# A graph network on one core: edges outside the ranges ranked, listed on chip and handled 128 at a time

## The chip, the cores and the metric

The kernel runs on one core of one Trainium2 chip. The metric is the device time of one execution in microseconds (us), less being better; where several runs are shown it is their median. The core has five engines with queues of their own: TensorE (PE, with PEld for the loading of its weights), VectorE (DVE), ScalarE (ACT), GpSimd (POOL) and SyncE (SP). SP only starts transfers; POOL and ACT start some too. Indirect transfers, which take their row numbers from a table, are all started by POOL.

## The reference, cut to what matters

Two layers over one graph of 6250 nodes with 512 features and 100000 edges, sorted by their destination. Before each layer there is a layer norm and a ReLU, and each layer's result is added to its input.

```python
# layer 0
agg = segment_sum(x[src], dst, num_segments=N)
neigh = agg * (1 / maximum(deg, 1))[:, None]
h = x @ W_self + b_self + neigh @ W_neigh
# then layer norm, PReLU, and + x
# layer 1, per edge
h = edge_feats                                  # 8 numbers an edge
for W in (W_mlp1, W_mlp2, W_mlp3): h = c * silu(h @ W / sqrt(W.shape[0]))
w1, w2, w3, w4 = split(h @ W_mlp4 / sqrt(HIDDEN), 4)
p1 = w1 * s0 * y0;   p2 = (w2 * s0) x y1;   p3 = w3 * s1 * y0;   p4 = w4 * (s1 . y1) / sqrt(3)
out = linear maps of segment_sum(those, receiver)
```

s0 and s1 are rows of the linearly mapped nodes at the edge's source, y0 and y1 the edge's four attributes. Destinations are drawn as 6250 times the square of a uniform number, so low nodes have many edges and high nodes few.

## The kernel before, in words

It is written engine by engine with semaphores by hand; nothing schedules it. Nodes are 49 tiles of 128. The 100000 edges are 196 groups of 512 edges (NG), each of 4 tiles of 128 (TJ); two groups make one of 98 windows (NW).

Stage A walks the 49 node tiles: layer norm, ReLU, the product with W_neigh into table0, and the residual to memory. Its step has a ring between DVE and ACT (L899 to L913). SP moves the data, POOL zeroes the sum table acc0 (L493 to L498). After the loop a chain of small DVE operations (L920 to L967) makes out of the sorted destinations where each group begins, which tiles stand how far from that, and which groups have edges outside the range; SP writes the resulting counts to memory as lists and reads them back.

Stage B walks the 196 groups. POOL gathers 4 x 128 rows of table0 by source (L508); PE sums them by a selection matrix into windows and runs the edge network, whose result `hidden` goes to memory; POOL adds a pair's sums into acc0 (L534). A pair's sums cover 128 nodes, and each tile of edges covers 32 from the start of its side. Stage C (DVE, beside B) makes layer 0's result tile by tile, and stage E the mapped table1, its barrier the second.

Stage D walks the groups again. PE's step, per group: the edge weights of the next group in two halves (L1300, `edge_weights`), between them for even groups the placing of the last window (L1350, `place_sums`) and for odd ones the output maps (L1368, `output_maps`), then the sums by selection (L1311 and L1321, `sum_sides`). DVE, per tile: one selection of 128x128 (L1077, `select_y`), then the products of weights and gathered rows (L1087, L1090). POOL gathers (L508) and adds the window to `out` (L524). SP loads indices and `hidden`, four groups ahead.

An edge whose destination lies outside the range of its window or side is not in those sums. Its group is *flagged*, and `general_pass` redoes every flagged group whole: all 512 edges are gathered again, and for each window that the group reaches there is one step of selection, sums and add. For B it stands ahead of the main loop, for D behind it. The numbers of flagged groups and their steps lie in `meta_row`.

## Time and profile before

| | us |
|---|---|
| median of 3 runs (3014.88 to 3021.76) | 3020.05 |
| the profiled execution | 3015.91 |
| its span | 3014.3 |
| stage A with the chain behind it | 0 to 248 |
| first gather of B | 250.54 |
| stages B and C | to 1432 |
| stage E | to 1532 |
| head of D, to the first steady group | 1532 to 1569 |
| D loop | to 2815 |
| D's general pass and the end | to 3014.3 |

The span is what the profiler saw; the execution is 1.6 us longer. The trace gives for each operation its start, its length, and how long its engine had been idle before and which work ended that idle time. Several operations of one kind in a row are one line, with their count and the time of all. An operation that overlaps the next one's start counts as busy until its end, so distances between starts tell more of a pace than lengths do.

### The profile page before, as it was taken

To read this page: it belongs to the slowest core of one execution; us is meant where nothing else is said; L and a number is where in the kernel's file an instruction comes from. 1 tells how busy PE (TensorE), PEld (TensorE's weight loads), DVE (VectorE), ACT (ScalarE), POOL (GpSimd) and SP (SyncE) were. 2 spreads that over 40 slices of the span, in tenths; PEclk is the share of its full clock that TensorE was granted. 3 is DMA by queue.
4 is the path that set the end of the run, shared out by engine and by line. 5 is a ranking of instruction groups with operands and counts; after the bars stand their busy time and mean duration, and the time that the engine had idled before them with its cause. 6 is when DMAs were issued, how large, how long until landed. Compare 5 with 4: busy or idle time off the path is not lost.

```text
span 3014.3 us, 67620 instructions
## 1 busy us (share of the span) xinstructions
PE 2705.8 (90%) x18336; PEld 1431.0 (47%) x18337; DVE 1940.7 (64%) x4640; ACT 1237.2 (41%) x3294; POOL 1836.4 (61%) x1891
## 2 busy tenths in 40 slices
PE   6992988898888888988859999999999999999886
PEld 3441444444444444444735555555555555555554
DVE  4552001223344567778349999999999999999443
ACT  3441666666666666665522222222222222222211
POOL 1113777777777777776036666666666666666222
PEclk9996999999999999989979999999999999999998
DMA  7773888998999999999357777777777787777332
GB/s 228 249 250 100 229 237 244 251 253 254 262 263 270 267 282 284 283 271 269 145 188 209 205 205 205 205 206 205 205 207 206 202 209 204 204 207 205 75 81 61
DMA packets 337670, 646.85 MB, mean 215 GB/s; under 512 B 101876, under 2 KB 158020, under 8 KB 337512
## 3 DMA queue, kind: packets, MB, share of 16 engines
q0 software_dynamic: 163600, 492.24, 60.6%
q1 hardware_dynamic: 107400, 112.08, 12.5%
q10 hardware_dynamic: 66640, 42.18, 4.5%
q8 instruction: 14, 0.23, 0.0%
q14 instruction: 16, 0.13, 0.0%
HBM read 500.72 MB, written 145.58 MB: 214 GB/s over the span
## 4 chain that ended last, share of the span: by engine, by line
PE 60%; issue 10%; POOL 9%; DMA 8%; ACT 5%; DVE 4%; ACTq 2%; POOLq 2%; DVEq 0%; SPq 0%
PE psum L1300 14%; PE psum L1321 8%; PE psum L1368 7%; PE psum L1311 7%; PE psum L1350 6%; DMA rows_alone<-table,src_idx 5%; POOL rows_alone L508 5%; PE psum L1214 4%; PE psum L1228 4%; POOL work L508 3%; PE psum L1185 3%; PE psum L1202 2%; PE psum L1276 1%; DVE stats L899 1%; PE psum L1339 1%
## 5 line engine op out<-in xcount | busy, mean ns | idle before, releaser
L508 POOL DMA_INDIRECT rows_alone<-table,src_idx x824 | 812.7, 986 | 533.3 <-issue 295.4
L508 POOL DMA_INDIRECT work<-table,src_idx x784 | 772.1, 985 | 320.8 <-issue 218.4
L1300 PE MATMUL psum<-big 64*128 64x512 f32 x1648 | 472.4, 648 | 31.7 <-DMA big<-hidden 18.7
L1090 DVE TENSOR_TENSOR big<-psum,rows_alone 128x768 f32<-128x768 f32 x432 | 409.2, 947 | 0.0
L1090 DVE TENSOR_TENSOR big<-psum,work 128x768 f32<-128x768 f32 x392 | 371.4, 947 | 0.0
L1228 PE MATMUL psum<-net 128*128 128x256 f32 (+1 forms) x1176 | 359.0, 426 | 3.0 <-ACT net L721 2.1
L1004 DVE TENSOR_SCALAR deg<-late 128x1 f32<-128x1 f32 x49 | 7.4, 150 | 524.6 <-DMA late<-acc 524.6
L1321 PE MATMUL psum<-big 128*32 128x256 f32 x4704 | 290.2, 380 | 0.0
L1077 DVE SCALAR_TENSOR_TENSOR big<-iota_n,big 128x128 f32<-128x128 f32 x784 | 270.3, 345 | 11.1 <-DMA big<-in_attr_cols 11.1
L835 ACT ACTIVATE big<-psum 128x128 f32<-128x128 f32 x109 | 30.3, 278 | 584.9 <-POOLq L523 538.1
L1228 PEld LDWEIGHTS psum<-net 128*128 128x128 f32 (+1 forms) x1176 | 195.8, 192 | 120.5 <-issue 104.5
L1368 PEld LDWEIGHTS psum<-big 128*128 128x128 f32 x1744 | 202.9, 191 | 89.1 <-issue 73.2
L1321 PEld LDWEIGHTS psum<-big 128*32 128x32 f32 x4704 | 153.1, 110 | 185.7 <-issue 118.5
L721 ACT ACTIVATE net<-psum 128x256 f32<-128x256 f32 x588 | 185.2, 371 | 116.9 <-PE psum L1228 114.2
L1368 PE MATMUL psum<-big 128*128 128x128 f32 x1744 | 223.6, 281 | 6.6 <-ACT big L830 6.5
L1087 DVE TENSOR_TENSOR big<-psum,rows_alone 128x256 f32<-128x256 f32 x432 | 181.6, 420 | 68.8 <-DMA rows_alone<-table,src_idx 43.3
L1202 PE MATMUL psum<-sums_sb,pick 128*128 128x512 f32 x392 | 221.7, 650 | 0.0
L685 ACT ACTIVATE apart<-iota_n,away_t 128x32 f32<-128x32 f32 x784 | 187.5, 310 | 79.3 <-issue 73.9
L1350 PEld LDWEIGHTS psum<-big 128*128 128x128 f32 x1568 | 182.4, 191 | 74.9 <-issue 74.9
L830 ACT ACTIVATE big<-psum 128x1024 f32<-128x1024 f32 x109 | 111.7, 1025 | 245.5 <-PE psum L1350 219.6
L1311 PE MATMUL psum<-big 128*32 128x512 f32 x1568 | 209.7, 607 | 0.0
L1350 PE MATMUL psum<-big 128*128 128x128 f32 x1568 | 201.0, 281 | 0.9 <-issue 0.9
(164 smaller groups left out, 3657.1 us busy)
## 6 DMA issues: line engine op xcount, KB each, us to landing
out<-big POOLq DMA_DIRECT2D x109, 256.0 KB, 4.2
big<-hidden SPq DMA_DIRECT2D x206, 128.0 KB, 2.0
acc<-work POOLq DMA_DIRECT2D x98, 256.5 KB
hidden<-net ACTq DMA_DIRECT2D x98, 256.0 KB
acc<-late POOLq DMA_DIRECT2D x53, 256.5 KB, 3.4
rows_alone<-table,src_idx POOLq DMA_INDIRECT x824, 3.6
late<-acc SPq DMA_DIRECT2D x49, 256.5 KB
work<-in_x SPq DMA_DIRECT2D x49, 256.0 KB, 3.3
```

Source lines behind the costliest of these rows:

```text
L508: nc.gpsimd.indirect_dma_start(rows[s][:, j * D:(j + 1) * D], None, table, bass.IndirectOffsetOnAxis(ap=src_idx[s][:, j:j + 1], axis=0)).t ...
L685: nc.scalar.activation(apart[:, a * SIDE:(a + 1) * SIDE], iota_n[:, 0:SIDE], ACT.Abs, bias=away_t[:, bass.ds(k * TJ + a, 1)])
L721: nc.scalar.activation(to, psum[:, 5 + n, 0:HALF], ACT.Silu, scale=scales[n]).then_inc(net_silu[n], 1)
L1077: nc.vector.scalar_tensor_tensor(to, iota_n[:, 0:n].unsqueeze(1).to_broadcast([P, 4, n]), rel_of, y.unsqueeze(2).to_broadcast([P, 4, n]), ...
L1090: nc.vector.tensor_tensor(u.rearrange("p (a m c) -> p a m c", a=2, m=4)[:, :, 1:4, :], w[:, 2 * MUL:].rearrange("p (a c) -> p a c", a=2).u ...
L1202: last = nc.tensor.matmul(psum[:, 3, :], pick[:, s, P:], sums_sb[:, s % 2, 0:D], start=not final, stop=final, skip_group_check=True)
L1228: nc.tensor.matmul(psum[:, 5 + n, 0:HALF], w, h, start=True, stop=True).then_inc(net_layer[n], 1)
L1300: nc.tensor.matmul(psum[:, 2 * i2 + a, :], h3_in[part, s, i2 * P:(i2 + 1) * P], w4_sb[part, :], start=True, stop=True).then_inc(x_.weights, 1)
L1311: done = nc.tensor.matmul(psum[side, 4, :], sel_y[:, b, 0, :], prod[:, b, 0:D], start=first, stop=final, skip_group_check=True)
L1321: done = nc.tensor.matmul(to, sel_y[:, b, 1 + m, :], u, start=first and m == 0, stop=final and m == 2, skip_group_check=True)
L1350: last = nc.tensor.matmul(psum[:, 6 + c // 4, (c % 4) * P:(c % 4 + 1) * P], sum_sb[:, c * P:(c + 1) * P], place[:, s2, :], start=True, sto ...
L1368: last = nc.tensor.matmul(psum[:, 6, m * MUL:(m + 1) * MUL], sumT_sb[:, at * P:(at + 1) * P], wout_sb[:, 2 * min(m, 1) + c, :], start=(c = ...
```

## The change

- **Ranking, on DVE in A.** Its steps 1 to 36 each have a piece of work inside (`chores`). They compute the places of nodes and tiles that the chain after the loop computed before, and what the head of D computed, and they also mark every edge outside its range and rank the marked ones with running sums, apart for B and for D. The metadata is stored at step 7 and loaded at step 9. SP loads x first and the destinations behind it, and zeroes acc0 in place of POOL.
- **Listing, on POOL.** Eight lists in memory, four for each stage, are filled with zeros at the start. For each flagged group POOL loads its number, copies its places and its edge numbers (128x4 each), and writes the numbers with 4 indirect writes, one per tile, and waits for them. Then `load_records` reads the first 128 numbers of each list and gathers those edges' records, a new input of 24 numbers an edge.
- **Leftovers.** The first 128 of a stage are handled as one tile: for B ahead of its loop (`leftover_b`), for D with its own little network, products, sums and maps (`leftover_d`). `more_leftovers` takes further ones, 128 at a time, if there are more.
- **The D loop.** PE runs both halves of the edge weights, and then the placing or the maps. DVE makes a group's selections with one comparison (for the next group, between its second and third tile) and one multiplication.
- **Loads.** Edge attributes, the last weights and the first indices of D are loaded ahead of the second barrier, B's first indices ahead of the first. The general passes are gone.

The diff, cut to its core:

```diff
-        def general_pass(eng, x, step):
-
-            more_at, before_at, units_at, list_at = (
-                (MORE, BEFORE, UNITS, LIST) if x is bx else (MORE_D, BEFORE_D, UNITS_D, LIST_D))
-            n_units = eng.value_load(meta_row[0:1, units_at:units_at + 1], min_val=0, max_val=NG)
-            with eng.If(n_units > 0):
-                with eng.Fori(0, n_units) as u:
-                    g = eng.value_load(meta_row[0:1, bass.ds(u + list_at, 1)], min_val=0, max_val=NG - 1)
-                    n_more = eng.value_load(meta_row[0:1, bass.ds(g + more_at, 1)], min_val=1, max_val=NT)
-                    before = eng.value_load(meta_row[0:1, bass.ds(g + before_at, 1)], min_val=0, max_val=NG * NT)
-                    with eng.Fori(0, n_more) as w:
-                        step(x, g, w, before + w)
...
+        def more_leftovers(eng, x, turn, n, step):
+
+            extra = eng.value_load(meta_row[0:1, EXTRA + n:EXTRA + n + 1], min_val=0, max_val=NG * TJ)
+            with eng.If(extra > 0):
+                with eng.Fori(0, extra) as i:
+                    eng.wait_ge(turn, i + 1)
+                    hold(eng)
+                    step(x, i + 1)
...
+                if isinstance(n, int) and n == 0:
+                    sp.dma_start(dst_r_i[:, :], dst_rows).then_inc(s_dst, 16)
...
+                    sp.dma_start(acc0[bass.ds((n - 2) * P, P), :], zero).then_inc(s_zero, 16)
...
+                if isinstance(n, int) and n == 7:
+                    store_meta()
+                if isinstance(n, int) and n == 9:
+                    load_meta()
...
-            for c in range(5):
-                sp.dma_start(lists[c, :, :], need_i[:, c:c + 1]).then_inc(s_need_out, 16)
...
+            sp.wait_ge(c_h2, NT)
...
+            sp.dma_start(attr, attr_cols).then_inc(s_attr, 16)
...
+            sp.wait_ge(bm.added, NW * 16)
             for s in range(D_SLOTS):
-                inputs_d(dm, s, s, s)
-            sp.dma_start(attr, attr_cols).then_inc(s_attr, 16)
+                idx_d(s, s)
+            barrier(sp, 2)
+
+            for s in range(D_SLOTS):
+                hidden_d(s, s)
...
+            for left in (*left_b, *left_d):
+                whole = left.rearrange("(p n) a -> p (n a)", p=P)
+                pool.dma_start(whole[:, 0:AW], zero.bitcast(I32)).then_inc(s_list_zero, 16)
+                pool.dma_start(whole[:, AW:], zero[:, 0:LIST_ROWS // P - AW].bitcast(I32)).then_inc(s_list_zero, 16)
...
+            pool.wait_ge(s_pos, 1)
+            for n, (left, pos, copied, filled) in enumerate(zip((left_b, left_d), (pos_b, pos_d), s_four, s_scattered)):
+                pos_i = pos.bitcast(I32)
+                n_units = pool.value_load(meta_row[0:1, UNITS + n:UNITS + n + 1], min_val=0, max_val=NG)
+                with pool.If(n_units > 0):
+                    with pool.Fori(0, n_units) as u:
+                        g = pool.value_load(meta_row[0:1, bass.ds(u + LIST + 2 * n * P, 1)], min_val=0, max_val=NG - 1)
+                        nc.gpsimd.tensor_copy(pos_4[:, :], pos_i[:, bass.ds(g * TJ, TJ)]).then_inc(copied, 1)
+                        nc.gpsimd.tensor_copy(id_4[:, :], ids_i[:, bass.ds(g * TJ, TJ)]).then_inc(copied, 1)
+                        pool.wait_ge(copied, (u + 1) * 2)
+                        hold(pool)
+                        for j in range(TJ):
+                            nc.gpsimd.indirect_dma_start(
+                                left[j], bass.IndirectOffsetOnAxis(ap=pos_4[:, j:j + 1], axis=0), id_4[:, j:j + 1], None
+                            ).then_inc(filled, 16)
+                        pool.wait_ge(filled, (u + 1) * TJ * 16)
+                        hold(pool)
+
+            def load_records(x_, left, row, rec, n, c):
+
+                for j in range(TJ):
+                    pool.dma_start(id_part[:, c, j:j + 1], left[j][bass.ds(row, P), :]).then_inc(x_.ids_in, 16)
+                pool.wait_ge(x_.ids_in, n * TJ * 16)
                 hold(pool)
-                pool.dma_start(acc0[bass.ds(t * P, P), :], zero).then_inc(s_zero, 16)
-            pool.dma_start(acc0[NP:WINDOW_ROWS, :], zero).then_inc(s_zero, 16)
-            pool.dma_start(out[NP:WINDOW_ROWS, :], zero[:, 0:D]).then_inc(s_zero, 16)
-            pool.wait_ge(s_zero, 16 * (WINDOW_ROWS // P + 1))
+                nc.gpsimd.tensor_tensor(id_half[:, c, :], id_part[:, c, 0:2], id_part[:, c, 2:4], ALU.add
+                                        ).then_inc(x_.id_made, 1)
+                pool.wait_ge(x_.id_made, n * 2 - 1)
+                hold(pool)
+                nc.gpsimd.tensor_tensor(id_x[:, c:c + 1], id_half[:, c, 0:1], id_half[:, c, 1:2], ALU.add
+                                        ).then_inc(x_.id_made, 1)
+                pool.wait_ge(x_.id_made, n * 2)
+                hold(pool)
+                nc.gpsimd.indirect_dma_start(rec[:, :], None, records,
+                                             bass.IndirectOffsetOnAxis(ap=id_x[:, c:c + 1], axis=0)).then_inc(x_.rec_in, 16)
+
+            load_records(bx, left_b, 0, rec_b, 1, 0)
+            load_records(dx, left_d, 0, rec_d, 1, 1)
+            pool.sem_inc(bl_turn, 1)
+            pool.sem_inc(dl_turn, 1)
+            pool.wait_ge(bx.rec_in, 16)
+            pool.wait_ge(dx.rec_in, 16)
...
-            def general_b(x_, g, w, k):
-                pool.wait_ge(x_.idx_in[0], (k + 1) * 16)
-                pool.wait_ge(x_.summed, (k + 1) * TJ)
-                hold(pool)
-                for j in range(TJ):
-                    nc.gpsimd.indirect_dma_start(
-                        rows[B_SLOTS - 1][:, j * D:(j + 1) * D], None, table0,
-                        bass.IndirectOffsetOnAxis(ap=src_idx_x[:, j:j + 1], axis=0)).then_inc(x_.rows_in[0], 16)
-                add_before(x_, acc0, stage_x, k, 1)
-                next_row(g, w)
-                pool.wait_ge(x_.added, (k + 1) * 16)
-                pool.sem_inc(x_.stage_free, 1)
...
+                    more_leftovers(pool, bl, bl_turn, 0, leftover_b)
+                    gather_leftover(bx, table0, rec_b, rows_xb, 1)
...
-            def general_d(x_, g, w, k):
-                pool.wait_ge(x_.idx_in[0], (k + 1) * 16)
-                for j in range(TJ):
-                    pool.wait_ge(x_.prod, k * TJ + j + 1)
-                    hold(pool)
-                    gather_tile(x_, table1, 0, j)
-                add_o_before(k)
-                next_row(g, w)
-            general_pass(pool, dx, general_d)
-            add_o_before(n_steps(pool, dx))
...
+                if n == 15:
+                    setup.link(nc.vector.tensor_tensor_scan(rank_e, far, far, 0.0, ALU.add, ALU.max))
+                if n == 16:
+                    setup.link(nc.vector.tensor_copy(rank_last[:, 0:1], rank_e[:, NG * TJ - 1:NG * TJ]))
+                    setup.link(nc.vector.tensor_tensor(pos_b, far, rank_e, ALU.mult))
...
+                if n == 31:
+                    leftover_places(1, pos_d)
+                    dve.sem_inc(s_pos, 1)
...
+            def matches(k):
+
+                nc.vector.tensor_tensor(match[:, :, :], iota_n[:, 0:SIDE].unsqueeze(1).to_broadcast([P, TJ, SIDE]),
+                                        rel[:, bass.ds(k * TJ, TJ)].unsqueeze(2).to_broadcast([P, TJ, SIDE]),
+                                        ALU.is_equal).then_inc(dm.match, 1)
+
+            def selections_y(k, s):
+
+                for a in range(SIDES):
+                    dve.wait_ge(dm.tile[a], k + 1)
+                dve.wait_ge(dm.match, k + 1)
                 nc.vector.tensor_tensor(
-                    u.rearrange("p (a m c) -> p a m c", a=2, m=4)[:, :, 1:4, :],
-                    w[:, 2 * MUL:].rearrange("p (a c) -> p a c", a=2).unsqueeze(2).to_broadcast([P, 2, 3, MUL]),
-                    row[:, MUL:].rearrange("p (m c) -> p m c", m=3).unsqueeze(1).to_broadcast([P, 2, 3, MUL]),
-                    ALU.mult).then_inc(x_.prod, 1)
-
-            def d_step(i, s, first=False):
+                    sel_y[:, s % 2 * TJ:s % 2 * TJ + TJ, :, :],
+                    match[:, :, :].unsqueeze(2).to_broadcast([P, TJ, 4, SIDE]),
+                    attr[:, bass.ds(k * TJ * 4, TJ * 4)].rearrange("p (j c) -> p j c", c=4).unsqueeze(3)
+                    .to_broadcast([P, TJ, 4, SIDE]), ALU.mult)
+
+            def d_step(i, s, first=False, last=False):
 
                 k = i * D_SLOTS + s
+                selections_y(k, s)
+                dve.wait_ge(dm.rows_in[s], (i + 1) * 16 * TJ)
                 for j in range(TJ):
-                    col = k * TJ + j
-                    dve.wait_ge(dm.tile[j], k + 1)
-                    select_y(sel_y[:, s % 2 * TJ + j, :, :], rel_d[:, bass.ds(col, 1)], attr[:, bass.ds(col * 4, 4)],
-                             SIDE)
-                    if j == 0:
-                        dve.wait_ge(dm.rows_in[s], (i + 1) * 16 * TJ)
                     products(dm, s, k, j)
+                    if j == 1 and not last:
+                        dve.wait_ge(dm.prod, k * TJ + 1 + TJ * dm.slots)
+                        matches(k + 1)
...
                     if known is None or known + 1 < NG:
                         edge_weights(dm, i1, s1, k + 1, i2)
-                    if i2 == 0 and (known is None or known >= 2):
-                        if s % 2 == 0:
-                            place_sums(dm, w - 1, 1 - s // 2)
-                        else:
-                            output_maps(dm, w - 1)
+                if known == 0:
+                    leftover_maps(dx, 1)
+                if known == 2:
+                    pe.wait_ge(dx.act, 7)
+                if known is None or known >= 2:
+                    if s % 2 == 0:
+                        place_sums(dm, w - 1, 1 - s // 2)
+                    else:
+                        output_maps(dm, w - 1)
                 sum_sides(dm, s, k, w, first=(s % 2 == 0), final=(s % 2 == 1))
```

`leftover_places` adds the lanes' offset to the ranks and sends unmarked edges to rows behind the list. What follows are instructions in the order of each engine's queue.

PE in the D loop before: two groups, an even one and an odd one. `big` holds weights, selections and products.

```order
L1300 MATMUL psum<-big 128x512 x2
L1350 MATMUL psum<-big 128x128 x8
L1300 MATMUL psum<-big 128x512 x2
L1311 MATMUL psum<-big 32x512 x4
L1321 MATMUL psum<-big 32x2x128 x8
L1321 MATMUL psum<-big 32x256 x4
L1300 MATMUL psum<-big 128x512 x2
L1368 MATMUL psum<-big 128x128 x8
L1300 MATMUL psum<-big 128x512 x2
L1311 MATMUL psum<-big 32x512 x4
L1321 MATMUL psum<-big 32x2x128 x8
L1321 MATMUL psum<-big 32x256 x4
```

The same two groups of PE after; L1519 is the edge weights, L1552 the placing, L1493 the maps, L1530 and L1540 the sums.

```order
L1519 MATMUL psum<-late,big 128x512 x4
L1552 MATMUL psum<-big 128x128 x8
L1530 MATMUL psum<-big 32x512 x4
L1540 MATMUL psum<-big 32x2x128 x8
L1540 MATMUL psum<-big 32x256 x4
L1519 MATMUL psum<-late,big 128x512 x4
L1493 MATMUL psum<-late,big 128x128 x8
L1530 MATMUL psum<-big 32x512 x4
L1540 MATMUL psum<-big 32x2x128 x8
L1540 MATMUL psum<-big 32x256 x4
```

The placing or the maps stood between the halves of the edge weights, and now stand behind both.

POOL ahead of B's loop before, from the zeroing of acc0 in a loop to the redone group.

```order
L496 DMA acc<-late 128x513
L493 REGISTER_ALU
L493 COMPARE_AND_BRANCH
L497 DMA acc<-late 128x513
L498 DMA out<-late 128x512
L508 DMA rows_alone<-table,src_idx 128x512 x8
L508 DMA work<-table,src_idx 128x512 x4
```

POOL after, one turn of the loop over flagged groups for B's lists; a second loop for D's is like it.

```order
L532 ISA
L533 TENSOR_LOAD meta_row
L533 ISA x2
L534 ISA
L534 COPY pos<-late 128x4
L535 ISA
L535 COPY id<-net 128x4
L536 ISA
L539 DMA left_b<-id,pos 100736x1 x4
L542 ISA
L532 REGISTER_ALU
L532 COMPARE_AND_BRANCH
```

And what follows those loops on POOL: the record loads for B and for D, ahead of the first barrier.

```order
L548 DMA id_part<-left_b 128x1 x4
L551 TENSOR_TENSOR id_half<-id_part 128x2
L555 TENSOR_TENSOR id_x<-id_half 128x1
L559 DMA rec_b<-in_records,id_x 128x24
L548 DMA id_part<-left_d 128x1 x4
L551 TENSOR_TENSOR id_half<-id_part 128x2
L555 TENSOR_TENSOR id_x<-id_half 128x1
L559 DMA rec_d<-in_records,id_x 128x24
```

The gathers of B stood right behind the zeroing; now they stand behind the loops over flagged groups and both record loads.

## Rows read from the trace of the kernel before

**Rows 1.** The page's busy times: share of the span, instructions.

```profile
PE 2705.8 (90%) x18336; PEld 1431.0 (47%) x18337; DVE 1940.7 (64%) x4640; ACT 1237.2 (41%) x3294; POOL 1836.4 (61%) x1891
```

**Rows 2.** Stretches: length, busy us of PE, PEld, DVE, ACT, POOL; clock, DMA share, GB/s.

```profile
250.00:1430.00 1180.00, 1009.76 (x5528) 499.32 (x5528) 498.35 (x1582) 738.79 (x2455) 894.62 (x893) 0.92 0.90 255
...
1432.00:1532.00 100.00, 78.27 (x576) 69.31 (x574) 25.62 (x83) 57.46 (x96) 0.00 (x0) 0.98 0.38 143
...
1569.00:2815.00 1246.00, 1243.95 (x10913) 662.52 (x10912) 1186.35 (x2426) 302.40 (x488) 840.79 (x864) 1.00 0.78 203
```

**Rows 3.** Timeline of POOL, B's start: start, length, operation, [idle before].

```profile
250.54 1.04 POOL L508 DMA_INDIRECT rows_alone<-table,src_idx  x1 [25.04 <-DMA src_idx<-in_src_g]
...
266.11 0.95 POOL L562 DMA_INDIRECT work<-table,src_idx_x  x1 [0.30 <-issue]
...
298.07 1.06 POOL L508 DMA_INDIRECT work<-table,src_idx  x1 [9.35 <-PE psum L1172]
...
313.73 0.98 POOL L534 DMA_DIRECT2D acc<-work  x1 [4.64 <-PE psum L1193]
```

**Rows 4.** Timeline of POOL, last regular add, general pass, last add.

```profile
2818.48 0.86 POOL L524 DMA_DIRECT2D out<-big  x1 [7.52 <-ACT big L836]
2822.84 1.07 POOL L508 DMA_INDIRECT rows_alone<-table,src_idx  x1 [3.50 <-issue]
...
3004.11 0.89 POOL L552 DMA_DIRECT2D out<-big  x1 [20.84 <-ACT big L836]
```

**Rows 5.** Transfers by kind: count, KB each, median us to landing.

```profile
out<-big POOLq DMA_DIRECT2D x109, 256.0 KB, 4.2
...
rows_alone<-table,src_idx POOLq DMA_INDIRECT x824, 3.6
...
lists<-need_i SPq DMA_DIRECT2D x5, 0.5 KB, 6.4
```

**Rows 6.** Timeline of PE in the D loop.

```profile
2205.65 1.13 PE L1300 MATMUL psum<-big 64*128 64x512 f32 x4
2206.71 2.05 PE L1368 MATMUL psum<-big 128*128 128x128 f32 x16
2208.69 1.13 PE L1300 MATMUL psum<-big 64*128 64x512 f32 x4
2209.75 1.06 PE L1311 MATMUL psum<-big 128*32 128x512 f32 x8
2210.63 1.48 PE L1321 MATMUL psum<-big 128*32 128x256 f32 x24
2212.04 1.13 PE L1300 MATMUL psum<-big 64*128 64x512 f32 x4
```

**Rows 7.** Timeline of PE at the D loop's first steady group.

```profile
1568.75 1.99 PE L1300 MATMUL psum<-big 64*128 64x512 f32 x8
1570.67 1.07 PE L1311 MATMUL psum<-big 128*32 128x512 f32 x8
```

**Rows 8.** Timeline of DVE in the D loop.

```profile
2200.42 0.42 DVE L1087 TENSOR_TENSOR big<-psum,rows_alone 128x256 f32<-128x256 f32 x1 [0.34 <-PE psum L1300]
...
2201.62 0.34 DVE L1077 SCALAR_TENSOR_TENSOR big<-iota_n,big 128x128 f32<-128x128 f32 x1
2201.88 0.42 DVE L1087 TENSOR_TENSOR big<-psum,rows_alone 128x256 f32<-128x256 f32 x1
```

**Rows 9.** Groups by line and shape: count, busy us, mean ns, idle before.

```profile
L1077 DVE SCALAR_TENSOR_TENSOR big<-iota_n,rel_w,big 128x512 f32<-128x512 f32 x40 | 27.4, 747 | 1.7 <-DVE rel_w L1125 1.7
```

**Rows 10.** Timeline, head of D: first load, first gather.

```profile
1532.34 0.34 SPq L445 DMA_DIRECT2D big<-in_dst_cols  x1
...
1546.72 1.06 POOL L508 DMA_INDIRECT rows_alone<-table,src_idx  x1 [117.20 <-DMA src_idx<-in_src_g]
```

**Rows 11.** Timeline of DVE in A.

```profile
105.56 0.43 DVE L908 COPY big<-work 128x512 f32 x1 [1.48 <-ACT work L652]
...
223.49 0.43 DVE L908 COPY big<-work 128x512 f32 x1 [1.48 <-ACT work L652]
```

More of the change, by code:

```diff
@@ L877, in _ @@
[L877 to L883 removed]
+            by_tile = "p (u a) -> p u a"
@@ new lines, in leftover_places, with kill_pads @@
+            def leftover_places(n, pos):
+                setup.link(nc.vector.tensor_scalar(rank_e, pos, 0.0, shift_e[:, n:n + 1], ALU.is_gt, ALU.mult))
+                setup.link(nc.vector.scalar_tensor_tensor(pos.bitcast(I32), pos, lane_cap[:, :], rank_e,
+                                                          ALU.add, ALU.add))
+            def kill_pads(rel_t):
+                for t, col in DEAD_TILES:
+                    part = max(0, N_EDGES - t * P)
+                    for p0 in range(part, P, 32) if part else (0,):
+                        setup.link(nc.vector.memset(rel_t[p0:p0 + 32 if part else P, col:col + 1], DEAD))
@@ new lines, in leftover_sums @@
+            def leftover_sums(x_, n):
+                pe.wait_ge(x_.dve, (n - 1) * X_LAST_D + X_PROD)
+                nc.tensor.matmul(psum[:, 4, :], sel_x[:, 0, :], prod_x[:, 0:D], start=True, stop=True)
+                for m in range(3):
+                    to = psum[:, 5, :].rearrange("p (c v) -> p c v", c=4)[:, m::3 - m, :]
+                    u = prod_x[:, D:].rearrange("p (c v) -> p c v", c=4)[:, 0::1 + m, :][:, 0:2, :]
+                    last = nc.tensor.matmul(to, sel_x[:, 1 + m, :], u, start=(m == 0), stop=(m == 2),
+                                            skip_group_check=True)
+                last.then_inc(x_.pe, 1)
```

783 lines of the change are left out of this document (440 added, 343 removed).

## The prediction, made before the changed kernel was run

> **What bounds the kernel now.** I began with the page's head: PE is busy 2705.8 us, 90% of the span, and POOL 1836.4 [rows 1]. Such an average says little of a program with stages, so next I took the busy times by stage [rows 2]. In B (250 to 1430 us) POOL is busy 894.62 of 1180 us, and each of its gathers shows 0.95 us and 0.30 us ahead of it with no releaser but issue [rows 3]. That is 1.25 us a gather, and with the adds between them POOL is full: work of POOL that leaves the start of B, or comes to it, counts one for one. In the D loop (1569 to 2815) PE is busy 1243.95 of 1246 us: PE bounds it. What follows, from 2815 to the end, is the general pass of D, where one unit at a time goes through gather, products, sums, maps and add, and nothing overlaps [rows 4]. So I cost the change in four places: that tail, the D loop, the head of D, and what lies ahead of B's main stream.
>
> **The tail goes.** POOL issues the last regular add (L524) at 2818.48 and the last add of the general pass (L552) at 3004.11 [rows 4]; what comes after the one came after the other. There are 109 steps of output maps in D, 98 windows and 11 more [rows 5]: ten redone windows and the last flush. In the changed kernel this pass is not there; the edges out of range, which I count from the reference's index draw as 9 for B and 110 for D, fit one pass of 128 each, placed ahead of the loops. Gain: 3004.11 - 2818.48 = **185.6 us**. Nothing hides it today and nothing replaces it there.
>
> **The D loop.** Its period is 6.39 us a group: L1300 starts at 2205.65, and the same place of the next group is 2212.04 [rows 6]. In it PE runs edge weights (L1300, x4, 1.06 us to the next), maps or placing (L1368, 1.98), edge weights again (1.06), and the sums (L1311 0.88, L1321 1.41). These have three shapes on the array: 64*128, 128*128 and 128*32. Before, the shape changes four times a group; afterwards the two halves of the edge weights stand together and it changes three times. What a change of shape costs is to be read at one place, where D begins and no maps stand between: eight L1300 in a row start at 1568.75 and L1311 at 1570.67, so 1.92 us for what takes 2 x 1.06 = 2.12 in the loop [rows 7]. I take **0.20 us** a group; maps followed by sums in place of maps followed by edge weights is not shown, so the price has bounds of 0 (that switch costs what was saved) and 0.25. 195 groups x 0.20 = **39 us** (0 to 49).
>
> The Trainium skill, "TensorEngine Tiling (Array Packing)", section "Key Properties", says that a change of tiling mode, other than a change of tile, drains the engine. That rule points the same way as the pair of rows, and speaks against the rival below in which the period stays; it gives no duration, and the sum needs none from it.
>
> This gain is only there if DVE keeps up. DVE spends 1.46 us on a tile (L1087 at 2200.42 and 2201.88), of which the selection L1077 is 0.26 (2201.62 to 2201.88), and has 0.34 us of waiting for PE at the first tile [rows 8]. So today it needs 4 x 1.46 = 5.84 a group, and 0.1 more for placing, an estimate. In its place come one multiplication of 128x512 and one comparison of 128x128 per group. The nearest row is L1077 at 128x512 in the general pass, 747 ns of busy time [rows 9]; the comparison I put at the 0.26 of the 128x128 form. 4 x 1.20 + 0.75 + 0.26 + 0.1 = 5.9 us, under 6.19. The new multiplication must wait for the sums of the group two before (it needs their buffer), which end when PE's group begins; from there 0.75 + 4 x 1.20 + 0.26 + 0.1 = 5.9 again, and PE wants the last of those products 1.0 us into its next group, at 6.19 + 1.0. That is 1.3 us of room. POOL needs 4 x 1.25 and half an add of some 1.2, 5.6 a group. So PE still sets the period, with less room than before. DVE's saving of 0.03 a group is worth nothing by itself.
>
> **The head of D.** From the first load (1532.34) to the first steady group (1568.75) it takes 36.4 us; the first gather only starts at 1546.72, behind a chain of loads and DVE work [rows 10], and now loads and index work are done before, under E, where DVE is busy 25.62 of 100 us and POOL not at all [rows 2]. That takes away about 12 of the 14.4 us. Back come the leftovers: records, a network of three layers, selection, products, sums and maps of one tile, one after the other, partly beside the first gathers. I estimate 4 us of it outside cover: **8 us** gained, between 4 (eight uncovered) and 14 (none).
>
> **Ahead of B.** Before, the first gather starts at 250.54; the redone unit fills POOL from 266.11 to 298.07, 32.0 us; and the first add waits 4.64 us for PE at 313.73 [rows 3]. So the stream behaves as if it had begun at 250.54 + 32.0 + 4.6 = 287.1. After, POOL must list the leftovers first. It can begin when DVE has ranked them, in step 31 of A. L908 stands at 105.56 in step 20 and at 223.49 in step 48, 4.21 a step, and waits 1.48 of it for ACT [rows 11]; that wait takes most of the new DVE work, a few us overflow. Step 31 is at 223.49 - 17 x 4.21 = 152. Then come ten flagged units (one for B, nine for D), one after the other since each waits for its landing. No row shows an indirect write of 4-byte elements, so I bound a unit. Issues: three spacings of 1.25 until the fourth starts, 3.75. Landing: 3.6 like an indirect gather, or 6.4 like the writes of need_i into lists, which are 4-byte elements too [rows 5]. Register loads, two small copies and their wait: between 0.6 and the 3.5 that stand at 2822.84 as issue alone ahead of a general step [rows 4]. That makes 8 to 14 us; I take 11, since the copies are certain and nothing else writes at random there. 110 us for ten. Two record loads follow, each four issues (5.0), a landing (3.6) and an indirect one (1.25), 20 us, and 3 to the first gather: 152 + 110 + 20 + 3 = 285. **Gain 2 us**, between 32 (units of 8) and -28 (units of 14). A itself ends under this, so DVE's chain after the loop, the writing of lists, and the zeroing moved to SP cost nothing while the listing is the longer; with units of 8 it still is.
>
> Here the Trainium skill speaks against the change: "DMA: Bandwidth & Descriptors", section "Specifications", says that transfers under 512 B make the DMA engine read, modify and write. The 4-byte row of 6.4 us against 3.6 agrees in direction; with it as the landing the unit is near the upper bound, and the sum would lose some 25 us.
>
> **Sum.** 185.6 + 39 + 8 + 2 = 234.6. The profiled execution took 3015.9 us, 1.6 beyond its span, so 2781.3; the median of the runs, 3020.05, lies 4.1 above it, so the forecast is **2785**.
>
> **Rivals.** (1) The period of D stays 6.39, because the switch from maps to sums costs what is saved, or because DVE binds: 2785 + 39 = 2824. For it: DVE is already within 0.34 us of PE. Against: the pair of rows at 1568.75 [rows 7]. (2) Listing is far slower: a unit takes 20 us, if each write waits behind the loads and stores of A; 90 us more, 2875. Against: the 6.4 us of the 4-byte row [rows 5] would have to become 13 or more. (3) Slower than before, by the same place taken to its end: B's gathers queue behind POOL's listing, and ten units must cost 234.6 us more, so one must take 11 + 23.5 = 34.5 us, at 40 us the time is 3075. It decides from a landing of some 27 us, four times that row. (4) The change doesn't do what it says: should more than 128 edges be listed for a loop, extra passes run before it, each with load, gather, add and wait, some 30 us with three landings and the network; one makes 2815.
>
> **How the numbers follow.** Chances: the forecast 0.62, (1) 0.20, (2) 0.10, (3) 0.03, (4) 0.05. The range takes the bounds of the terms, the two large ones at their ends: low 3020 - (185.6 + 49 + 14 + 32) = 2739, high 3020 - (185.6 + 0 + 8 - 28) = 2854. All ends together are unlikely, so 2745 to 2850; (2) and (3) and a part of the tails stay out. About 0.2%, 6 us, is what a measurement of this kernel can tell from no change. Faster 0.96; the same 0.01; slower 0.03.
>
> **What would show it.** In the changed profile: no stretch of slow PE and POOL after the last regular add; four indirect writes to B's lists and 36 to D's, with their spacing a unit; the first gather of B near 285; edge weights as x8 in a row in D and a period near 6.2, with DVE waiting; the first steady group of D some 28 us after the loads. I am wrong if the period stays 6.4, if the units are long, or if the lists hold over 128.

## The result and the profile after

The changed kernel takes 2893.89 us, the median of 4 runs (2890.10 to 2896.83), where the kernel before took 3017.47 in the runs beside it. The ratio is 0.959, with a 95% interval of 0.9569 to 0.9611. So it is faster, as forecast, but the time lies 109 us above the forecast of 2785 and outside the range.

The page's busy times after, to be read beside [rows 1]:

```profile
PE 2557.0 (88%) x17687; PEld 1368.9 (47%) x17687; DVE 1826.9 (63%) x4147; ACT 1212.7 (42%) x3246; POOL 1821.9 (63%) x1878
```

The span is 2890.2 us, 124.1 less than before. Marks that both traces have tell where the 124.1 come from. Each line is the stretch from the mark above to its own; for B before, the general pass and the wait of 4.6 us are put ahead of its first gather, as in the prediction.

| mark that ends the stretch | before | after | gained | forecast |
|---|---|---|---|---|
| first gather of B, by the prediction's count | 287.1 | 392.6 | -105.5 | 2 |
| last add of B | 1141.5 | 1145.2 | -3.7 | 0 |
| first load of D, behind E | 103.7 | 107.0 | -3.3 | 0 |
| last regular add of D | 1286.1 | 1236.9 | 49.3 | 47 |
| end | 195.8 | 8.6 | 187.3 | 185.6 |

The two last lines are as forecast. Here is the last add of D on POOL after, which stands 8.6 us ahead of the end where [rows 4] has 185.6 us of general pass behind its first row:

```profile
2881.64 0.85 POOL L623 DMA_DIRECT2D out<-big  x1 [7.50 <-ACT big L895]
```

PE in the D loop after, to be read beside [rows 6]. L1519 is the edge weights, L1493 the maps, L1530 and L1540 the sums:

```profile
2201.04 1.99 PE L1519 MATMUL psum<-late,big 64*128 64x512 f32 x8
2202.96 2.05 PE L1493 MATMUL psum<-late,big 128*128 128x128 f32 x16
2204.94 1.07 PE L1530 MATMUL psum<-big 128*32 128x512 f32 x8
2205.82 1.48 PE L1540 MATMUL psum<-big 128*32 128x256 f32 x24
2207.23 1.99 PE L1519 MATMUL psum<-late,big 64*128 64x512 f32 x8
```

From 2201.04 to 2207.23 there are 6.19 us, where [rows 6] has 6.39. The eight edge weights take 1.92 to the maps, the number of [rows 7], and the maps 1.98 to the sums, as they took to the edge weights before. DVE beside it, the multiplication and the comparison that took the place of L1077:

```profile
2201.59 0.69 DVE L1261 TENSOR_TENSOR big<-match,late 128x512 f32<-128x512 f32 x1 [0.30 <-PE psum L1540]
...
2204.61 0.28 DVE L1252 TENSOR_TENSOR match<-iota_n,rel 128x128 f32<-128x128 f32 x1
```

They cost 0.69 and 0.28 us, near the 0.75 and 0.26 of the prediction, and DVE waits 0.30 us for PE at the start of the group. So PE sets the period still.

The loss is ahead of B. The end of DVE's ranking, and POOL after: the first and the last write of the first listed unit, the first of the second unit, a unit near the end, the record loads behind the last unit, and the first gather of B:

```profile
161.25 1.04 DVE L972 SCALAR_TENSOR_TENSOR late<-late,lane_cap,net 128x784 int32<-128x784 f32 x1
...
165.95 1.07 POOL L539 DMA_INDIRECT left_b<-id,pos  x1 [0.92 <-POOL id L535]
...
170.30 0.98 POOL L539 DMA_INDIRECT left_b<-id,pos  x1 [0.30 <-issue]
...
190.51 1.15 POOL L539 DMA_INDIRECT left_d<-id,pos  x1 [0.84 <-POOL id L535]
...
341.93 0.98 POOL L539 DMA_INDIRECT left_d<-id,pos  x1 [0.82 <-POOL id L535]
...
345.75 0.97 POOL L539 DMA_INDIRECT left_d<-id,pos  x1 [0.30 <-issue]
356.29 0.19 POOL L534 COPY pos<-late 128x4 int32 x1 [9.57 <-issue]
...
357.42 0.98 POOL L539 DMA_INDIRECT left_d<-id,pos  x1 [0.82 <-POOL id L535]
...
370.36 2.23 POOL L548 DMA_DIRECT2D id_part<-left_b  x4 [8.14 <-DMA left_d<-id,pos]
...
392.56 0.97 POOL L574 DMA_INDIRECT late<-table,rec_b  x1 [9.15 <-issue]
```

DVE is through with the ranking at 162.3, where the prediction had 152. The first write starts at 165.95, behind register loads and copies, and the listing is over at 370.36. That is 20.4 us a unit for ten, where I had 11. The first unit takes 190.51 - 165.95 = 24.6 us, and one of the last ones 357.42 - 341.93 = 15.5. Most of it stands between the fourth write and what follows: 9.57 us of idle time at 356.29, with the next unit's register loads in it, and behind the last unit 8.14 us which the profile puts down to the landing. So of the 107.6 us by which the first gather is later than the forecast of 285, the late start is 10.3, the listing 98 (208.1 in place of 110), and the two record loads, 22.2 in place of 23, take 0.8 off. The transfers by kind show the landing directly, to be read beside the 3.6 and the 6.4 of [rows 5]:

```profile
left_d<-id,pos POOLq DMA_INDIRECT x36, 9.2
...
left_b<-id,pos POOLq DMA_INDIRECT x4, 13.3
```

And A suffers with it. Stretches of the changed kernel, columns as in [rows 2]:

```profile
150.00:250.00 100.00, 68.70 (x168) 31.61 (x168) 40.84 (x110) 29.75 (x56) 18.62 (x25) 0.85 0.92 144
250.00:300.00 50.00, 30.36 (x72) 14.09 (x72) 13.41 (x36) 12.73 (x24) 8.94 (x12) 0.80 0.84 122
300.00:350.00 50.00, 6.75 (x9) 2.52 (x8) 1.12 (x2) 2.28 (x4) 12.57 (x18) 0.56 0.28 45
350.00:400.00 50.00, 2.84 (x6) 1.43 (x6) 2.63 (x12) 2.54 (x10) 17.10 (x26) 0.50 0.10 25
1620.00:2870.00 1250.00, 1236.76 (x11072) 699.85 (x11070) 1146.73 (x2073) 317.75 (x514) 872.12 (x882) 0.99 0.78 209
```

A's loop, which was over at 224 before, runs to about 305 us. Between 150 and 250 us the DMA engines are busy 92% of the time and move 144 GB/s; from 300 to 400 us PE has nearly nothing to do and waits at the barrier for POOL. In the lines by group DVE's L1092 waits 59.3 us in A for x to land, where the same operation waited 6.8 us before.

### The profile page after: what moved, and what is told of

Its sections match the earlier page's. It is cut to its first block, busy times and chain, and to the rows that moved or that the text cites. A ratio compares the mean times of both kernels' runs of the same rounds, so it can differ in the third digit from the quotient of the medians.

```text
span 2890.2 us, 63710 instructions
## 1 busy us (share of the span) xinstructions
PE 2557.0 (88%) x17687; PEld 1368.9 (47%) x17687; DVE 1826.9 (63%) x4147; ACT 1212.7 (42%) x3246; POOL 1821.9 (63%) x1878
## 4 chain that ended last, share of the span: by engine, by line
PE 61%; DMA 12%; issue 8%; DVE 6%; POOL 6%; ACT 4%; ACTq 2%; POOLq 1%; DVEq 0%; SPq 0%
PE psum L1519 13%; PE psum L1540 9%; PE psum L1493 7%; PE psum L1552 7%; PE psum L1530 7%; PE psum L1390 5%; PE psum L1376 4%; DMA left_d<-id,pos 4%; PE psum L1347 4%; PE psum L1364 3%; DMA rows_alone<-table,src_idx 2%; POOL rows_alone L607 2%; POOL work L607 2%; PE psum L1438 1%; DMA work<-in_x 1%
## 5 line engine op out<-in xcount | busy, mean ns | idle before, releaser
L607 POOL DMA_INDIRECT work<-table,src_idx x784 | 782.0, 997 | 284.6 <-issue 226.7
L607 POOL DMA_INDIRECT rows_alone<-table,src_idx x784 | 772.9, 986 | 289.7 <-issue 224.1
L1519 PE MATMUL psum<-late,big 64*128 64x512 f32 x1568 | 392.3, 617 | 0.1
L1390 PE MATMUL psum<-net 128*128 128x256 f32 (+1 forms) x1176 | 372.9, 440 | 1.7 <-ACT net L778 1.0
L1234 DVE TENSOR_TENSOR big<-psum,rows_alone 128x768 f32<-128x768 f32 x392 | 370.7, 946 | 0.0
L1540 PE MATMUL psum<-big 128*32 128x256 f32 x4704 | 289.7, 379 | 0.0
L1540 PEld LDWEIGHTS psum<-big 128*32 128x32 f32 x4704 | 152.9, 110 | 184.6 <-issue 117.3
L1493 PEld LDWEIGHTS psum<-late,big 128*128 128x128 f32 x1584 | 184.3, 191 | 75.2 <-issue 73.2
L1519 PEld LDWEIGHTS psum<-late,big 64*128 64x128 f32 x1568 | 135.6, 186 | 174.3 <-issue 172.6
L1552 PEld LDWEIGHTS psum<-big 128*128 128x128 f32 x1568 | 182.4, 191 | 74.9 <-issue 74.9
L1530 PE MATMUL psum<-big 128*32 128x512 f32 x1568 | 208.8, 605 | 0.0
L1493 PE MATMUL psum<-late,big 128*128 128x128 f32 x1584 | 203.1, 281 | 1.1 <-ACT big L910 1.1
L1317 PE MATMUL psum<-work 128*128 128x512 f32 x392 | 200.8, 660 | 3.0 <-ACT work L713 3.0
L1552 PE MATMUL psum<-big 128*128 128x128 f32 x1568 | 201.0, 281 | 0.9 <-issue 0.9
```

What stands on the lines that cost most here:

```text
L607: nc.gpsimd.indirect_dma_start(rows[s][:, j * D:(j + 1) * D], None, table, bass.IndirectOffsetOnAxis(ap=src_idx[s][:, j:j + 1], axis=0)).t ...
L1234: yield nc.vector.tensor_tensor(u.rearrange("p (a m c) -> p a m c", a=2, m=4)[:, :, 1:4, :], w[:, 2 * MUL:].rearrange("p (a c) -> p a c", ...
L1317: last = nc.tensor.matmul(psum[:, 3 - s, :], h_t[:, 1 - s, c * P:(c + 1) * P], wn_sb[:, c, :], start=(c == 0), stop=(c == KC - 1))
L1390: nc.tensor.matmul(psum[:, 5 + n, 0:HALF], w, h, start=True, stop=True).then_inc(net_layer[n], 1)
L1493: last = nc.tensor.matmul(psum[:, 6, m * MUL:(m + 1) * MUL], sumT_sb[:, at * P:(at + 1) * P], wout_sb[:, 2 * min(m, 1) + c, :], start=(c = ...
L1519: nc.tensor.matmul(psum[:, 2 * i2 + a, :], h3_in[part, s, i2 * P:(i2 + 1) * P], w4_sb[part, :], start=True, stop=True).then_inc(x_.weights, 1)
```

## The experiments

**Two theories for the miss.** A unit writes 4 x 128 numbers of 4 bytes. Nearly all belong to edges that are not marked, and `leftover_places` sends these to row CAP + lane behind the list: 128 neighbouring 4-byte words, the same 512 bytes of a list in each unit. *Size*: each 4-byte write is dear wherever it goes. *Collision*: the writes are dear because they go to neighbouring words at the same time. The first run only moves these places apart:

```diff
-LIST_ROWS = CAP + 3 * P
+LIST_ROWS = CAP + P * P
...
-    setup.link(nc.vector.tensor_scalar(lane_cap[:, :], lane[:, :], float(CAP), None, ALU.add))
+    setup.link(nc.vector.tensor_scalar(lane_cap[:, :], lane[:, :], float(P), float(CAP), ALU.mult, ALU.add))
```

> Only the place changes to which unmarked edges' numbers are sent: behind the list, 512 bytes apart for each lane, in place of 128 neighbouring 4-byte words. In the changed kernel a unit of the listing took 14.3 us once A was over and 22 to 27 us beside A, and the first gather came at 393.8 us. Theory 'collision' (lanes write into one stretch of 512 bytes and wait for each other): a unit falls to about 10 us alone, less than 15 beside A, the first gather to about 300, the time to 2790 to 2830. Theory 'size' (each 4-byte write is dear by itself, wherever it goes): a unit stays at 14 us alone and over 20 beside A, the time at 2885 to 2900.

The 393.8 there is the first gather by L607, the operation right behind the leftovers' gather at 392.56. The run takes 2783.58 us (2780.22 to 2787.51), 110 less, below even the range of the theory of collision, and 0.9233 of before (0.9204 to 0.9262). POOL, first writes of the first two units and of two late ones, and B's first gather:

```profile
165.72 1.08 POOL L539 DMA_INDIRECT left_b<-id,pos  x1 [0.92 <-POOL id L535]
...
177.38 0.98 POOL L539 DMA_INDIRECT left_d<-id,pos  x1 [0.84 <-POOL id L535]
...
250.30 0.98 POOL L539 DMA_INDIRECT left_d<-id,pos  x1 [0.82 <-POOL id L535]
...
258.53 0.98 POOL L539 DMA_INDIRECT left_d<-id,pos  x1 [0.82 <-POOL id L535]
...
287.50 0.97 POOL L574 DMA_INDIRECT late<-table,rec_b  x1 [9.17 <-issue]
```

A unit now takes 9.1 to 12.0 us beside A and 8.2 to 8.6 alone, and the first gather comes at 287.5 where the prediction said 285. A nearly has its pace again (L1092 waits 19.6 us for x), as the stretch from 150 to 250 us shows: PE 88.68 us busy in place of 68.70, and less DMA time for more bytes.

```profile
150.00:250.00 100.00, 88.68 (x248) 39.49 (x248) 53.65 (x145) 43.40 (x83) 37.06 (x51) 0.95 0.72 225
```

So it is collision. As many writes of the same size, 512 bytes apart, cost about what the prediction's unit cost. The second run takes the unneeded writes away by a bound on the row:

```diff
-                                left[j], bass.IndirectOffsetOnAxis(ap=pos_4[:, j:j + 1], axis=0), id_4[:, j:j + 1], None
+                                left[j], bass.IndirectOffsetOnAxis(ap=pos_4[:, j:j + 1], axis=0), id_4[:, j:j + 1], None,
+                                bounds_check=CAP - 1, oob_is_err=False
```

> Numbers of unmarked edges are dropped by a bound on the row (list rows only), so 119 writes of 5120 are left; the 40 indirect transfers and their waits stay. If the writes themselves make the landing long and hold up A, by size or by collision: a unit of some 10 us, A's steps at 4.2 us all the way, the first gather near 285 and the time 2775 to 2800. If it is the indirect transfer as such, with its 128 elements, written or not: units as before, 2885 to 2900.

2783.45 us (0.9241; 0.9205 to 0.9277), the same as with the places apart; the first gather at 285.34. So 5001 more separate writes cost nothing that shows in the time. How far apart is enough? The third run puts 64 bytes between the places:

```diff
-LIST_ROWS = CAP + 3 * P
+LIST_ROWS = CAP + 16 * P
...
-    setup.link(nc.vector.tensor_scalar(lane_cap[:, :], lane[:, :], float(CAP), None, ALU.add))
+    setup.link(nc.vector.tensor_scalar(lane_cap[:, :], lane[:, :], 16.0, float(CAP), ALU.mult, ALU.add))
```

> As the run with 512 bytes between the lanes' places, with 64 bytes in place of them. If writes collide only within a stretch of 64 bytes: as there, first gather near 288 us and 2784. If within one of 512 bytes: units between 10 and 22 us, the first gather between 300 and 390, the time between 2795 and 2890.

2782.68 us (0.9227; 0.9201 to 0.9254). First writes of the last two units:

```profile
254.26 0.98 POOL L539 DMA_INDIRECT left_d<-id,pos  x1 [0.82 <-POOL id L535]
...
262.48 0.98 POOL L539 DMA_INDIRECT left_d<-id,pos  x1 [0.82 <-POOL id L535]
```

A unit takes 8.2 us alone, as with 512 bytes: 64 bytes are enough. Spacings between 4 and 64 bytes weren't tried, nor which part of the path makes the writes wait.

**How much of it was A's company?** The listing waits until A's last tile is through:

```diff
             pool.wait_ge(s_pos, 1)
+            pool.wait_ge(a_hn, NT)
```

> The listing begins when A's last tile is through. If units were long because A's transfers were beside them, all ten take 14.3 us, A ends near 230, and the first gather comes at 230 + 143 + 25, about 400 us: time 2890 to 2905, so contention cost almost nothing net. If the long units were long by their own kind (D's nine as against B's one, or the first ones), they take over 20 again and the time passes 2950.

2896.6 us (0.9623; 0.9589 to 0.9658), as the changed kernel. First writes of three units and B's first gather:

```profile
242.77 1.07 POOL L540 DMA_INDIRECT left_b<-id,pos  x1 [0.92 <-POOL id L536]
...
257.35 0.98 POOL L540 DMA_INDIRECT left_d<-id,pos  x1 [0.84 <-POOL id L536]
...
271.31 0.98 POOL L540 DMA_INDIRECT left_d<-id,pos  x1 [0.82 <-POOL id L536]
...
403.00 0.97 POOL L575 DMA_INDIRECT late<-table,rec_b  x1 [9.02 <-issue]
```

And the landing of D's writes, by kind:

```profile
left_d<-id,pos POOLq DMA_INDIRECT x36, 7.1
```

Units of 13.5 to 14.9 us from the first to the ninth: 14 is what colliding writes cost by themselves, whatever the list. The 20.4 of the changed kernel are those 14 and A's company: beside A its units take 21.9 to 26.7 us, while those with their places apart took 9.1 to 12.0 there. What the overlap saves is lost in the longer units, but for 10 us at B's first gather (392.56 and 403.00), of which the whole time shows 2.7; B took 9.1 us less in this trace.

**What does the listing cost in all?** In this run the loops over flagged units are left out, so the lists stay empty and the edges outside the ranges are not summed.

> The loops over flagged units on POOL are left out (the lists stay empty, so the leftovers' sums are not the right ones); all else stays. If the listing alone makes the miss: A's steps at 4.2 us throughout, the first gather near 255 us, 138 us earlier than 393.8, and the time 2745 to 2765. If something else holds up A (the zeroing on SP, DVE's work inside A), A ends far after 230 us and the time is above 2780.

2744.16 us (0.911; 0.9081 to 0.9139).

```profile
250.50 0.98 POOL L557 DMA_INDIRECT late<-table,rec_b  x1 [66.99 <-issue]
```

The first gather comes at 250.5. That is A's own end with its barrier. The collision costs 392.6 - 287.5 = 105 us of start, and the listing without collision another 37.

**Is the D loop's gain the change of shape?** The maps go back between the halves of the edge weights:

```diff
                 for i2 in range(2):
                     if known is None or known + 1 < NG:
                         edge_weights(dm, i1, s1, k + 1, i2)
-                if known is None or known >= 2:
-                    if s % 2 == 0:
-                        place_sums(dm, w - 1, 1 - s // 2)
...
+                    if i2 == 1:
+                        continue
...
+                    if known is None or known >= 2:
+                        if s % 2 == 0:
+                            place_sums(dm, w - 1, 1 - s // 2)
...
```

> In the changed kernel PE's placing and maps go back between the two halves of the edge weights, and nothing else. If the change of shape on the array is what fell from 6.39 to 6.19 us a group, the period is 6.39 again and the time 39 us longer, 2930 to 2936. If the period fell because DVE's selections became cheaper, it stays at 6.19 and the time at 2894.

2923.2 us (2920.18 to 2926.14), 29 more than the changed kernel's median. PE in the loop:

```profile
2201.35 1.13 PE L1519 MATMUL psum<-late,big 64*128 64x512 f32 x4
2202.41 2.05 PE L1493 MATMUL psum<-late,big 128*128 128x128 f32 x16
2204.40 1.13 PE L1519 MATMUL psum<-late,big 64*128 64x512 f32 x4
2205.45 1.07 PE L1530 MATMUL psum<-big 128*32 128x512 f32 x8
2206.34 1.48 PE L1540 MATMUL psum<-big 128*32 128x256 f32 x24
2207.75 1.13 PE L1519 MATMUL psum<-late,big 64*128 64x512 f32 x4
```

The period is 6.40, with the old steps of 1.06 and 1.98, though DVE has its cheaper selections. From the first load of D to the end of the span this run takes 1284.6 us, against 1245.4 in the changed kernel: 39.1 more, which is 195 x 0.20. The profiled execution as a whole is only 34.3 us longer, since what lies ahead of D happened to be 4.8 us shorter here. So the gain is the order on PE, all of it. That it is the change of shape in that order stays a reading of [rows 7]: no run changes the order and keeps the number of changes.

**A version that beats both.** D's list isn't wanted until D, and POOL has nothing to do in E. In this run, which keeps the bound of the second one, POOL lists B's one unit in A and keeps D's places in memory; behind B's last add it loads them back into the gathers' buffers, lists D's nine units and loads their records (`list_units` is the loop over one stage's flagged groups):

```diff
+            pool.dma_start(kept, pos_d.bitcast(I32)).then_inc(s_lists_out, 16)
+            list_units(0, pos_b, ids_i)
...
             pool.wait_ge(bm.added, NW * 16)
+            pool.dma_start(pos_e.bitcast(I32), kept).then_inc(s_lists_in, 16)
...
+            list_units(1, pos_e, ids_e.bitcast(I32))
+            load_records(dx, left_d, 0, rec_d, 1, 1)
...
             barrier(pool, 2)
```

> Dropped writes as in the run that skips them, and D's nine units and its record load moved from ahead of the first barrier to POOL's idle 107 us of stage E (places kept in memory in between). If ahead of B only the listing stands in the way, the first gather comes at 250 us as in the run without lists, E is as long as before since 9 x 8.5 + 11 = 88 us fit in it, and the time is 2742 to 2752. If listing disturbs E or reaches past its end, more: up to 2785.

2744.46 us, 0.9107 of before (0.9085 to 0.9128), and as fast as the run without lists. B's first gather on POOL:

```profile
246.08 0.97 POOL L581 DMA_INDIRECT late<-table,rec_b  x1 [63.44 <-issue]
```

And the end of E, POOL's gather of D's records and SP's first load of D:

```profile
1486.18 1.02 POOL L569 DMA_INDIRECT rec_d<-in_records,id_x  x1 [0.87 <-POOL id_x L565]
...
1495.90 1.75 SPq L470 DMA_DIRECT2D big<-hidden  x4
```

From B's last add, at 1387.00, to that load E takes 108.9 us, the run with the bound alone 108.5, the run without lists 104.1 and the kernel before 103.7. So the 37 us that the listing had still cost at the start are gone, and E pays little for them (the run below that repeats this version has 111.5), though POOL's listing with its load of records is now about as late as ACT: the load follows the gather of the records by 9.7 us, and ACT's last store, at 1493.82, by 2.1.

**The 3.3 us in E.** ACT in E of the changed kernel has one long stop, 6.67 us of waiting for its own store of table1:

```profile
1588.89 0.69 ACT L863 ACTIVATE work<-psum,scale 128x512 f32<-128x512 f32 x1 [6.67 <-DMA table<-work]
```

The load of 1.6 MB of edge attributes had been issued 11 us ahead of it. It is cut into seven here, on top of the version with D's listing in E:

```diff
-            sp.dma_start(attr, attr_cols).then_inc(s_attr, 16)
+            for n in range(7):
+                sp.wait_ge(e_up, 24 + 3 * n)
+                sp.dma_start(attr[:, n * 448:(n + 1) * 448],
+                             attr_cols[:, n * 448:(n + 1) * 448]).then_inc(s_attr, 16)
...
-            dve.wait_ge(s_attr, 16)
+            dve.wait_ge(s_attr, 7 * 16)
```

> As the run with D's listing in E, with the 1.6 MB of edge attributes loaded in seven pieces, one for every three tiles of E, in place of one load. If the 6.67 us that ACT waits in E of the changed kernel for its store of table1 is due to that load ahead of it: the stop is gone and the time some 5 us shorter than that run's, 2737 to 2747. If not, the same as it.

2744.04 us (0.9101; 0.9077 to 0.9125), no faster. Yet the stop is gone, with no wait over 0.8 us for a store of table1 (1.2 in the run after this one). The rows at E's end, ACT's last store, POOL's gather of the records and SP's first load of D, show why:

```profile
1486.72 0.35 ACTq L869 DMA_DIRECT2D table<-work  x1
...
1490.08 1.01 POOL L572 DMA_INDIRECT rec_d<-in_records,id_x  x1 [0.87 <-POOL id_x L568]
1499.06 1.75 SPq L473 DMA_DIRECT2D big<-hidden  x4
```

ACT's last store stands at 1486.72, 7.1 us earlier than in the version without the pieces. But POOL's listing isn't through, and POOL waits for its records too; D's first load comes 9.0 us behind their gather, and by the profile it is POOL that SP waits for at the barrier, where it was ACT in the version without the pieces. What ACT gained in E was given back at the barrier: from B's last add, at 1387.49, to that load it takes 111.6 us. In the run after this POOL doesn't wait for the records there, since those who read them wait for them; the pieces stay:

```diff
             load_records(dx, left_d, 0, rec_d, 1, 1)
             pool.sem_inc(dl_turn, 1)
-            pool.wait_ge(dx.rec_in, 16)
             barrier(pool, 2)
```

> As the run with the attributes in pieces, but POOL goes into the second barrier without waiting for the landing of D's records (the engines that read them wait for them by themselves). In that run ACT was through with E at 1486.7 us, 7 us earlier than without the pieces, while POOL went on to 1490 and the first load of D came at 1499. If POOL's listing and its wait held the barrier and ate the gain: the first load of D comes 5 to 7 us earlier, at 1492 to 1494, and the time is 2736 to 2741. If something else held it: 2744.

> The run with D's listing in E once more, to compare with the run without POOL's wait on one chip: 2742 to 2748.

2742.04 us (2737.67 to 2747.15) without that wait, 2747.40 (2737.68 to 2747.99) for the version with D's listing in E once more. D's first load comes 3.7 us earlier than with the wait and the pieces, where 5 to 7 were expected. From B's last add to D's first load the one takes 107.3 us and the other 111.5. The gather of the records and that load, without the wait:

```profile
1487.92 1.02 POOL L572 DMA_INDIRECT rec_d<-in_records,id_x  x1 [0.87 <-POOL id_x L568]
...
1495.41 1.75 SPq L473 DMA_DIRECT2D big<-hidden  x4
```

The load comes 7.5 us behind the gather, in place of 9.0 and, in the version once more, 9.3. That is 1.8 of the 4.2; the rest, some 2.5, is in the listing itself, which takes 99.8 us from B's last add to the gather here and 102.3 there, though its code is the same. In the whole time the two can't be told apart: their ranges overlap, and the ratios to before are 0.9101 (0.9083 to 0.9119) and 0.9109 (0.9090 to 0.9127). POOL is still the last at the barrier, by the profile. What these runs settle is that D's listing in E is worth 2783 - 2744 = 39 us beside the bound, the two together 150 against the changed kernel, and that loads in pieces add nothing to it which can be measured.

## Why the prediction was wrong

- **The tail: right.** 187.3 us gained, forecast 185.6. The rest of 1.7 is behind the last add, where the end comes 8.6 us later in place of 10.2.
- **The D loop: right, and for the reason given.** Period 6.19, gain 39, and the undone order gives the 39 us back. The price came from two rows of the trace [rows 7], though nothing in the loop itself showed it. The Trainium skill's rule ("TensorEngine Tiling (Array Packing)", "Key Properties") that a change of mode drains the engine agrees; the measured price of one is 0.20 us here.
- **The head of D: right.** The stretch to the last regular add gained 49.3, of which 39 is the loop, so by the difference 10 for the head, where I had 8.

```profile
1644.79 1.75 SPq L467 DMA_DIRECT2D big<-hidden  x4
...
1647.81 1.00 POOL L607 DMA_INDIRECT rows_alone<-table,src_idx  x1 [0.30 <-issue]
```

  These are the first load of D, SP's four in a row, and POOL's first gather of a regular tile, 3.0 us behind it, where [rows 10] has 14.4: 11.4 gained, near the 12 of the prediction. So the leftovers' tile took some 1 us of it back, where I had 4.
- **Ahead of B: wrong.** The step that failed is the landing in the price of a unit. The prediction took it between 3.6 and 6.4 us, from a gather of whole rows and from the write of a list [rows 5], and ended at 11 us a unit, 14 at most. It was 9.2 and 13.3, and the unit 20.4. What I didn't do was to ask *where* the writes go. The diff tells that all unmarked edges of a lane have one row, and that the lanes' rows are neighbours; I said in the text on the change that they go behind the list, and never priced it. Colliding writes alone, with a landing of 7.1, would about have met the upper bound of 14; what carried the unit past it is that they and A's transfers hold each other up. A second term was missed: the start. The prediction said that a few us of the new DVE work overflow, and put none into its 152; it was 162.3, and in the run without lists DVE is also through only at 163.6. Why wasn't tried.
- **The 287.5 without collision is in part luck.** The landing holds there, with units of 8.2 to 12.0 us, but the first gather lies so near the forecast of 285 because two errors meet: the start some 10 us late, and ten units 99.5 us long (165.72 to 265.26) in place of 110.
- **Rival (2)**, 20 us a unit, has the size that was measured. Its cause, writes that wait behind the traffic of A, is there, but only with the collision: beside A the colliding units took 21.9 to 26.7 us and the others 9.1 to 12.0. I gave it 0.10, since the 4-byte row would have had to double; that row is of writes that don't collide the same way.
- **The rule on small transfers.** The prediction set the Trainium skill's rule ("DMA: Bandwidth & Descriptors", "Specifications") that under 512 bytes the engine reads, modifies and writes, against the sum. The unit did go the way that it pointed, but not by size alone: 4-byte writes 64 bytes apart cost no more than leaving them out.
- **B and E: 7.0 us unforeseen, and open.** Seven traces have the same code in B and in E: the changed kernel, the places 512 and 64 bytes apart, the bound, the listing behind A, no lists, and the old order on PE. B takes 1136.1 to 1148.3 us in them and E 104.1 to 108.5, so the 3.7 of B can't be told from scatter, and the 3.3 of E hardly. The attribute load ahead of table1's store may have a part in E, since the long stop went and ACT was through 7.1 us earlier with the load in pieces. But the run without lists has such a stop too, of 5.43 us, and the shortest E of the seven; that the barrier would follow is not shown.
- **The range.** It took the ends of the unit from 8 to 14. At its high end it left the head of D at 8, where that term's own lower bound was 4; with that it is 2858, still too low. The real cause had no row in the trace of before, and so belonged in the rivals with a larger chance and its own time: with units of 20, the prediction has 2875 in its rival (2), 19 below what came, and 10 of these are the late start.

## What to carry to other kernels

Ask of a scattered write not only how many and how large, but which addresses go out together: a common place for what isn't wanted makes neighbours of all of it. Drop such writes by a bound, or put them 64 bytes apart, and let no wait on them stand ahead of a stage that doesn't read them. On PE, group matmuls by their shape on the array; the price of a change is to be read wherever the trace has the same pieces with and without one.

## What the runs showed of the hardware

Neighbouring 4-byte writes by indirect transfers landed in 9.2 us (median of 36), 13.3 in the first unit beside A, in 7.1 behind A, and they kept other transfers waiting: A's stretch of 150 to 250 us had 92% busy DMA at 144 GB/s with them and 72% at 225 GB/s when they were spread. A unit of 512 such writes cost 13.5 to 14.9 us by itself; 8.2 to 8.3 when 64 or 512 bytes apart or dropped. And one change of the array's shape less in a group of matmuls saved 0.20 us, 39 us in 195 groups.
